# A two-layer graph network on one core: TensorE's edge stages with three signals a group

## The chip, the cores and the metric

The kernel runs on one core of one Trainium2 chip. The metric is the device time of one execution in microseconds (us), the median of several runs. TensorE is called PE here, VectorE DVE, ScalarE ACT, GpSimd POOL and SyncE SP.

## The reference

`x` holds 100,000 nodes of 96 features, `src` and `dst` the ends of 50,000 edges (sorted by `dst`), `edge_attr` 32 features an edge. Two layers of the same shape run one after the other, and the result is added to `x` and normalised.

```python
def _egnn_conv(x, src, dst, edge_attr, W_msg, W_edge, W_root, b):
    msg = x[src] @ W_msg + edge_attr @ W_edge
    agg = jax.ops.segment_max(msg, dst, num_segments=x.shape[0])
    agg = jnp.where(jnp.isneginf(agg), 0.0, agg)
    return agg + x @ W_root + b
...
c1 = jax.nn.leaky_relu(_egnn_conv(X, src, dst, edge_attr, W1_msg, W1_edge, W1_root, b1))
c2 = jax.nn.leaky_relu(_egnn_conv(c1, src, dst, edge_attr, W2_msg, W2_edge, W2_root, b2))
...
x = _layernorm(x + c2)
```

## The kernel before, in words

The kernel has four stages: the edge stage of layer 0, its merge, the edge stage of layer 1, its merge. The change touches the two edge stages alone. Each engine runs its own instructions in the order in which its function writes them; semaphores hold the engines together, and no scheduler moves anything.

An edge stage does two things side by side. **Edges** come in 98 groups of 512 (`NE` = 98). POOL gathers the source rows of a group with four indirect transfers (L357), SP loads the edge features and one row of the keep mask. PE turns the four blocks (L414, into `et_ps`) and spreads the keep row over 96 partitions with one matmul (L419, `keep_ps`); ACT copies both out. PE then makes the messages (L425, one matmul of 512 columns, `em_ps`), DVE runs the segmented maximum over them (`scan`, L820), PE turns the result back (L433, `eb_ps`) and DVE stores it (`hold_chunks`, L827).

**Nodes** come in 98 units of 1,024 (`NU` = 98, `UB` = 8 blocks of 128), and each unit is worked on in two halves, the node groups (`NG` = 196, `C` = 4 blocks). PE turns a half (`turn_nodes`, L445, one of the two banks of `nt_ps`), ACT copies it to one of four slots of `nodes_t` (L591; in layer 1 it scales it, L593, and DVE takes the maximum with the unscaled copy in PSUM, L810: the leaky relu). PE multiplies it with the root weights (`root_of`, L454, one of two banks of `no_ps`) when two further halves have been turned (`LAG` = 2), and DVE (L838, layer 0) or ACT (L601, layer 1) reads the product for the store to `root`.

In layer 1 each edge group has two halves beside it. In layer 0 the nodes begin at group 13 (`NODES_AT`), so that 85 groups share 196 halves: two or three each. On PE an edge group is: the turn of the next group's edges and its keep row, a half turned, the messages, a root product, the previous group turned back, then another half turned and another root product.

PE signals after each of these steps with a semaphore of its own: `turned`, `keep_full`, `nt_full`, `em_full`, `no_full`, `eb_full`. `nt_done` counts the halves that are ready in `nodes_t`, `root_read` those read out of `no_ps`, `scanned` and `held` the edge groups past scan and store. The gathers and the loads wait for `turned` of the group four before (`EDGE_RING` = 4).

## Time and profile before

| | before |
|---|---|
| median of 3 runs | 2095.88 us (2093.12 to 2096.26) |
| profiled execution, its own time | 2097.07 us |
| its span, first to last instruction | 2095.1 us |
| PE busy, share of the span | 1662.0 us, 79% |
| DVE busy | 1315.8 us, 63% |
| POOL busy | 1248.7 us, 60% |
| ACT busy | 1070.2 us, 51% |
| mean granted PE clock, share of full speed | 0.926 |

The edge stages lie at about 25 to 543 us (layer 0) and 993 to 1498 us (layer 1), the merges behind each. A busy share is an average over stages with different limits, so the rows below are read stage by stage. An fp32 matmul shows as two instructions of PE (two passes), an fp32 transpose as one: the eight root products of a unit are 16 passes.

### The profile page before, as it was taken

Reading aid. Unit: us, or ns where it says so; the run is one execution under the profiler, and the core shown is the slowest. Engines: PE = TensorE matmul, PEld = TensorE weight load, DVE = VectorE, ACT = ScalarE, POOL = GpSimd, SP = SyncE. Lnnn points to the kernel's source line nnn. Section 1 sums busy time; section 2 is a strip of 40 time slices with the busy share of each in tenths; the row PEclk is TensorE's granted clock in tenths of the full one; section 3 lists DMA queues with packets and bytes.
Section 4 is the critical chain, followed back from the end, with each engine's and each line's share of the span. In section 5 each row is a group of like instructions: output and inputs, shape, how many; then the busy total and the mean of one; then the engine's idle time right before and its main releaser. Section 6 shows DMA issues by size and latency. Waiting matters only on the chain.

```text
span 2095.1 us, 38070 instructions
## 1 busy us (share of the span) xinstructions
PE 1662.0 (79%) x11634; PEld 1399.7 (67%) x11634; DVE 1315.8 (63%) x2435; ACT 1070.2 (51%) x2403; POOL 1248.7 (60%) x1307
## 2 busy tenths in 40 slices
PE   4899999999877776676899999999976665566553
PEld 2388888888766666665577787777776555555553
DVE  4465555555544444443577777777468888888786
ACT  2144444444223343443466666666456667667676
POOL 7777777776244444444777777777466444454442
PEclk9799999999999999998899999999999878877886
DMA  4378888878356667675677777777658888888885
GB/s 72 70 199 221 236 224 232 233 219 231 140 186 211 223 235 245 235 243 190 175 211 213 205 219 210 214 210 213 218 167 246 237 229 242 244 237 242 234 237 153
DMA packets 537286, 440.16 MB, mean 210 GB/s; under 512 B 444819, under 2 KB 446170, under 8 KB 537098
## 3 DMA queue, kind: packets, MB, share of 16 engines
q1 hardware_dynamic: 469324, 282.86, 47.5%
q0 software_dynamic: 38032, 77.00, 13.7%
q10 hardware_dynamic: 29742, 77.88, 9.9%
q8 instruction: 107, 1.75, 0.4%
q14 instruction: 81, 0.66, 0.1%
HBM read 264.25 MB, written 173.37 MB: 209 GB/s over the span
## 4 chain that ended last, share of the span: by engine, by line
PE 41%; POOL 19%; DVE 13%; DMA 11%; issue 11%; ACT 4%; ACTq 0%; DVEq 0%; POOLq 0%; SPq 0%
POOL arena L357 17%; PE ps L535 15%; DMA arena<-in_x_dram 10%; PE ps L454 10%; PE ps L445 5%; DVE arena L899 4%; DVE stats L901 4%; PE ps L425 4%; DVE onehot L881 3%; ACT arena L657 2%; PE ps L414 2%; PE ps L433 2%; PE ps L419 2%; DVE arena L896 1%; DMA arena<-nodes,src_perm 1%
## 5 line engine op out<-in xcount | busy, mean ns | idle before, releaser
L535 PE MATMUL ps<-hold,onehot 128*128 x4688 | 664.8, 303 | 336.5 <-POOL onehot L402 185.8
L535 PEld LDWEIGHTS ps<-hold,onehot 128*128 128x128 f32 x4688 | 619.1, 214 | 383.2 <-issue 383.2
L357 POOL DMA_INDIRECT arena<-in_x_dram,src_all x392 | 378.6, 966 | 134.8 <-issue 116.0
L454 PEld LDWEIGHTS ps<-w_root,onehot 97*128 97x128 f32 x3136 | 395.4, 192 | 91.5 <-issue 90.8
L357 POOL DMA_INDIRECT arena<-nodes,src_perm x392 | 370.1, 944 | 128.8 <-issue 127.5
L454 PE MATMUL ps<-w_root,onehot 97*128 97x128 f32 x3136 | 413.7, 275 | 0.0
L820 DVE TENSOR_TENSOR_SCAN arena<-keep,arena,ps 96x512 f32<-96x512 bf16 x196 | 248.5, 1268 | 169.6 <-PE ps L425 168.8
L881 DVE TENSOR_TENSOR onehot<-count,rel 128x1024 f32<-128x1024 bf16 x147 | 195.6, 1341 | 243.4 <-PE ps L535 131.7
L402 POOL CAST onehot<-keep 128x1024 f32<-128x1024 uint8 x147 | 208.7, 1420 | 232.6 <-ACT ps L639 180.2
L657 ACT COPY arena<-ps 128x384 f32<-128x384 f32 x392 | 159.4, 492 | 339.9 <-PE ps L535 323.5
L373 POOL CAST arena<-onehot 128x1024 uint8<-128x1024 f32 x147 | 170.7, 1170 | 232.7 <-DVE onehot L881 232.0
L445 PE MATMUL ps<-ident,arena 128*96 128x128 f32 x1568 | 244.2, 278 | 0.0
L675 ACT ACTIVATE arena<-arena,small 128x96 f32<-128x96 f32 x588 | 216.3, 468 | 0.5 <-DVE small L915 0.5
L425 PE MATMUL ps<-arena,w_edge 128*96 128x512 f32 x392 | 209.7, 618 | 4.2 <-DVE arena L820 3.8
L591 ACT COPY onehot<-ps 96x512 f32<-96x512 f32 x196 | 114.9, 586 | 179.1 <-PE ps L445 179.0
L445 PEld LDWEIGHTS ps<-ident,arena 128*96 128x96 f32 x1568 | 162.4, 126 | 42.8 <-issue 42.7
L639 ACT COPY ps<-arena 128x384 f32<-128x384 f32 x392 | 171.4, 516 | 17.9 <-PE ps L522 17.9
L414 PE MATMUL ps<-ident,arena 128*128 128x128 f32 (+1 forms) x784 | 125.6, 284 | 63.8 <-DMA arena<-nodes,src_perm 29.6
L601 ACT COPY arena<-ps 128x384 f32<-128x384 f32 x196 | 93.9, 479 | 128.2 <-PE ps L454 127.3
L810 DVE TENSOR_TENSOR onehot<-ps,onehot 96x512 f32<-96x512 f32 x196 | 134.6, 687 | 33.7 <-ACT onehot L593 28.9
L414 PEld LDWEIGHTS ps<-ident,arena 128*128 128x128 f32 (+1 forms) x784 | 93.2, 146 | 73.9 <-issue 39.2
L838 DVE COPY arena<-ps 128x384 f32<-128x384 f32 x196 | 106.8, 545 | 51.2 <-PE ps L454 50.5
(105 smaller groups left out, 1554.8 us busy)
## 6 DMA issues: line engine op xcount, KB each, us to landing
root<-arena ACTq DMA_DIRECT2D x196, 384.0 KB
arena<-root SPq DMA_DIRECT2D x196, 384.0 KB, 4.2
nodes<-arena SPq DMA_DIRECT2D x49, 768.0 KB, 3.6
arena<-nodes SPq DMA_DIRECT2D x98, 384.0 KB
arena<-in_x_dram SPq DMA_DIRECT2D x97, 384.0 KB
arena<-in_x_dram SPq DMA_DIRECT2D x48, 768.0 KB, 7.3
out_dram<-arena SPq DMA_DIRECT2D x48, 768.0 KB, 4.9
keep<-onehot_bytes POOLq DMA_DIRECT2D x147, 128.0 KB, 3.0
```

The costliest lines, as they stand in the source:

```text
L357: nc.gpsimd.indirect_dma_start(out=gathered[t.ring][0:t.p, i, 0:D], out_offset=None, in_=table_in, in_offset=bass.IndirectOffsetOnAxis(ap= ...
L402: nc.gpsimd.tensor_copy(onehot[:, k % NS, :, :].rearrange("p t n -> p (t n)"), bytes_back[:, k % EDGE_RING, :]).then_inc(grown, 1)
L414: last = nc.tensor.transpose(et_ps[:, r:t.cols:C], gathered[t.ring][0:t.p, r, :], ident[0:t.p, 0:t.p])
L425: nc.tensor.matmul(em_ps[0:D, 0:t.cols], w_edge[:, t.layer, :], edges_t[t.b2][:, 0:t.cols], start=True, stop=True).then_inc(em_full, 1)
L445: last = nc.tensor.transpose(nt_ps[m % 2][0:D, i * P:(i + 1) * P], node_in[u % UNIT_RING][:, at:at + D], ident[:])
L454: last = nc.tensor.matmul(no_ps[m % 2][:, i * P:(i + 1) * P], nodes_t[m % NODE_RING][0:D + 1, i * P:(i + 1) * P], w_root[0:D + 1, layer * ...
L535: nc.tensor.matmul(ps[:, bass.ds(place_at, P)], onehot[:, k % NS, i, :], flat[:, bass.ds(chunks[i % WORDS], P)], start=False, stop=True, s ...
L639: nc.scalar.copy(slot[:, n % RING, :, 0:D], root_in[u % UNIT_RING][:, at:at + C * D].rearrange("p (j d) -> p j d", d=D),).then_inc(seeded[ ...
L657: nc.scalar.copy(nodes_out[s % 3][:, at:at + C * D].rearrange("p (j d) -> p j d", d=D), slot[:, n % RING, :, 0:D],).then_inc(evacuated[lay ...
L675: last = nc.scalar.activation(nodes_out[s % 3][:, at], nodes_out[s % 3][:, at], ACT.Identity, bias=small[:, 5 + 2 * (s % 2), j:j + 1], sca ...
L820: nc.vector.tensor_tensor_scan(msgs[t.b2][0:D, at], keep[0:D, t.b2, at], em_ps[0:D, at], msgs[1 - t.b2][0:D, GE - 1:GE], ALU.min, ALU.max) ...
L881: nc.vector.tensor_tensor(onehot[:, k % NS, 0:n, :], count[:].rearrange("p (a n) -> p a n", a=1).broadcast_to([P, n, P]), rel[:, k * BATCH ...
```

## The change

Every step of the edge stages keeps its arithmetic. PE's steps are put together under three signals. `edges_turned` comes after the keep matmul and covers the turn of the edges too. `roots_and_turn` makes the root products of a whole unit (the one before) and turns the next unit, under `unit_turned`. `messages_and_back` makes the messages and turns the previous group back, under `messaged`. A unit is no longer worked on in halves: `nt_ps` and `no_ps` are one buffer of two banks each, where they were two buffers of one bank, `nodes_t` has two slots of 1,024 columns, and ACT and DVE read a unit with one instruction. `LAG` is gone: the roots of a unit follow directly in the next call. In layer 1 each edge group has one unit; in layer 0, 98 units lie beside 85 groups, so 13 of them have two.

```diff
-NODE_RING = 4
-LAG = 2
+NODE_RING = 2
...
-        nodes_t = [onehot[:, i // 2, i % 2 * C:(i % 2 + 1) * C, :].rearrange("p t n -> p (t n)") for i in range(NODE_RING)]
+        nodes_t = [onehot[:, i, :, :].rearrange("p t n -> p (t n)") for i in range(NODE_RING)]
...
-        et_ps, keep_ps, nt_ps, no_ps, em_ps, eb_ps = bank[0], bank[1], bank[2:4], bank[4:6], bank[6], bank[7]
+        et_ps, keep_ps, nt_ps, no_ps, em_ps, eb_ps = bank[0], bank[1], ps[:, 2 * 512:4 * 512], ps[:, 4 * 512:6 * 512], bank[6], bank[7]
...
-        def node_groups(layer, g):
+        def units(layer, g):

             span = NE - first_nodes[layer]
             at = g - first_nodes[layer]
-            return range(0) if at < 0 else range(at * NG // span, (at + 1) * NG // span)
+            return range(0) if at < 0 else range(at * NU // span, (at + 1) * NU // span)
...
             def load_nodes(layer, u):
                 if u >= UNIT_RING:
-                    sp.wait_ge(nt_full, layer * NG + (u - UNIT_RING + 1) * UG)
+                    sp.wait_ge(unit_turned, turned_by(layer, u - UNIT_RING))
                 to = node_in[u % UNIT_RING]
...
                     last = nc.tensor.transpose(et_ps[:, r:t.cols:C], gathered[t.ring][0:t.p, r, :], ident[0:t.p, 0:t.p])
-                last.then_inc(turned, 1)
                 pe.wait_ge(keep_in[t.b2], DMA * (t.o // 2 + 1))
                 if t.o:
                     pe.wait_ge(kept, t.o)
-                nc.tensor.matmul(keep_ps[0:D, 0:t.cols], ones_row[:], keep[0:1, 2 + t.b2, 0:t.cols], start=True, stop=True).then_inc(keep_full, 1)
...
+                nc.tensor.matmul(keep_ps[0:D, 0:t.cols], ones_row[:], keep[0:1, 2 + t.b2, 0:t.cols], start=True, stop=True).then_inc(edges_turned, 1)
+
+            def roots_and_turn(layer, u):
+
+                if u:
+                    pe.wait_ge(nt_done, layer * NU + u)
+                    if layer * NU + u >= 2:
+                        pe.wait_ge(root_read, layer * NU + u - 1)
+                    for i in range(UB):
+                        last = nc.tensor.matmul(no_ps[:, i * P:(i + 1) * P], nodes_t[(u - 1) % NODE_RING][0:D + 1, i * P:(i + 1) * P],
+                                                w_root[0:D + 1, layer * D:layer * D + P], start=True, stop=True)
+                if u < NU:
                     tails = 1 if N % P and u % UNIT_RING == (NU - 1) % UNIT_RING and (layer or u == NU - 1) else 0
                     pe.wait_ge(block_in[u % UNIT_RING], DMA * (unit_uses(u, layer) + tails))
...
+                    if u == 0 and layer:
+                        pe.wait_ge(nt_done, NU)
+                    for i in range(UB):
+                        last = nc.tensor.transpose(nt_ps[0:D, i * P:(i + 1) * P], node_in[u % UNIT_RING][:, i * D:(i + 1) * D], ident[:])
+                last.then_inc(unit_turned, 1)
+
+            def messages_and_back(layer, g):
+
+                if layer * NE + g:
+                    pe.wait_ge(scanned, layer * NE + g)
+                if g < NE:
+                    t = EdgeGroup(layer, g)
+                    pe.wait_ge(et_done, t.o + 1)
+                    last = nc.tensor.matmul(em_ps[0:D, 0:t.cols], w_edge[:, layer, :], edges_t[t.b2][:, 0:t.cols], start=True, stop=True)
+                if g:
+                    t = EdgeGroup(layer, g - 1)
+                    if t.o:
+                        pe.wait_ge(held, t.o)
+                    for c, n in t.chunks:
+                        last = nc.tensor.transpose(eb_ps[0:n, c * D:(c + 1) * D], msgs[t.b2][0:D, c * P:c * P + n], ident[0:D, 0:D])
+                last.then_inc(messaged, 1)

...
             def edge_phase(layer):
                 pe.wait_ge(ones_set, layer + 1)
-                turned_n, rooted = 0, 0
                 turn_edges(EdgeGroup(layer, 0))
                 for g in range(NE):
-                    t = EdgeGroup(layer, g)
                     if g + 1 < NE:
                         turn_edges(EdgeGroup(layer, g + 1))
-                    groups = node_groups(layer, g)
-                    if layer == 0 and turned_n == 0 and groups:
-                        pe.wait_ge(merged_off, 2)
-                    for i, n in enumerate(groups):
-                        turn_nodes(layer, n)
-                        turned_n += 1
-                        if i == 0:
-                            messages(t)
-                        if turned_n > LAG:
-                            root_of(layer, rooted)
-                            rooted += 1
-                        if i == 0 and g:
-                            turn_back(EdgeGroup(layer, g - 1))
-                    if not groups:
-                        messages(t)
-                        if g:
-                            turn_back(EdgeGroup(layer, g - 1))
+                    for u in units(layer, g):
+                        if layer == 0 and u == 0:
+                            pe.wait_ge(merged_off, 2)
+                        roots_and_turn(layer, u)
+                    messages_and_back(layer, g)
                     if layer == 0 and g in (TABLES_AT, TABLES_AT + 1):
                         tables(g - TABLES_AT)
-                while rooted < NG:
-                    root_of(layer, rooted)
-                    rooted += 1
-                turn_back(EdgeGroup(layer, NE - 1))
+                roots_and_turn(layer, NU)
...
-            def read_nodes(layer, n):
-                m = layer * NG + n
-                act.wait_ge(nt_full, m + 1)
-                if m >= NODE_RING:
-                    act.wait_ge(no_full, m - NODE_RING + 1)
-                if m == NG:
+            def read_nodes(layer, u):
+                act.wait_ge(unit_turned, turned_by(layer, u))
+                if layer and u == 0:
...
-            def read_root(n):
-                m, u = NG + n, n // UG
-                act.wait_ge(no_full, m + 1)
-                if n % UG == 0:
-                    act.wait_ge(root_stored[u % UNIT_RING], DMA * (unit_uses(u, 1) - 1))
-                at = n % UG * C * D
-                nc.scalar.copy(root_out[u % UNIT_RING][:, at:at + C * D].rearrange("p (j d) -> p j d", d=D), no_ps[m % 2].rearrange("p (j k) -> p j k", k=P)[:, :, 0:D]).then_inc(root_read, 1)
+            def read_root(u):
+                act.wait_ge(unit_turned, turned_by(1, u + 1))
+                act.wait_ge(root_stored[u % UNIT_RING], DMA * (unit_uses(u, 1) - 1))
+                nc.scalar.copy(root_out[u % UNIT_RING].rearrange("p (j d) -> p j d", d=D), no_ps.rearrange("p (j k) -> p j k", k=P)[:, :, 0:D]).then_inc(root_read, 1)
...
-            def leaky_nodes(n):
-                m = NG + n
-                dve.wait_ge(nt_scaled, n + 1)
-                nc.vector.tensor_tensor(nodes_t[m % NODE_RING][0:D, :], nt_ps[m % 2][0:D, :], nodes_t[m % NODE_RING][0:D, :], ALU.max).then_inc(nt_done, 1)
+            def leaky_nodes(u):
+                dve.wait_ge(nt_scaled, u + 1)
+                to = nodes_t[u % NODE_RING][0:D, :]
+                nc.vector.tensor_tensor(to, nt_ps[0:D, :], to, ALU.max).then_inc(nt_done, 1)
...
             def scan(t):
-                dve.wait_ge(em_full, t.o + 1)
+                dve.wait_ge(messaged, messaged_by(t.layer, t.g))
                 dve.wait_ge(kept, t.o + 1)
-                if t.o >= 2:
-                    dve.wait_ge(eb_full, t.o - 1)
                 if t.o:
                     dve.wait_ge(scanned, t.o)
...
             def hold_chunks(t):
-                dve.wait_ge(eb_full, t.o + 1)
+                dve.wait_ge(messaged, messaged_by(t.layer, t.g + 1))
...
+            def read_root(u):
+                dve.wait_ge(unit_turned, turned_by(0, u + 1))
+                if u >= UNIT_RING:
                     dve.wait_ge(root_stored[u % UNIT_RING], DMA * (u // UNIT_RING))
-                at = n % UG * C * D
-                nc.vector.tensor_copy(root_out[u % UNIT_RING][:, at:at + C * D].rearrange("p (j d) -> p j d", d=D), no_ps[n % 2].rearrange("p (j k) -> p j k", k=P)[:, :, 0:D]).then_inc(root_read, 1)
+                nc.vector.tensor_copy(root_out[u % UNIT_RING].rearrange("p (j d) -> p j d", d=D), no_ps.rearrange("p (j k) -> p j k", k=P)[:, :, 0:D]).then_inc(root_read, 1)

...
             def edge_phase(layer):
-                taken, rooted = 0, 0
                 if layer == 1:
                     leaky_edges(EdgeGroup(layer, 0))
                 for g in range(NE):
-                    t = EdgeGroup(layer, g)
                     if layer == 1 and g + 1 < NE:
                         leaky_edges(EdgeGroup(layer, g + 1))
-                    groups = node_groups(layer, g)
-                    for i, n in enumerate(groups):
+                    for u in units(layer, g):
                         if layer == 1:
-                            leaky_nodes(n)
-                        taken += 1
-                        if i == 0:
-                            scan(t)
-                        if taken > LAG:
-                            if layer == 0:
-                                read_root(rooted)
-                            rooted += 1
-                        if i == 0 and g:
-                            hold_chunks(EdgeGroup(layer, g - 1))
-                    if not groups:
-                        scan(t)
-                        if g:
-                            hold_chunks(EdgeGroup(layer, g - 1))
+                            leaky_nodes(u)
+                        elif u:
+                            read_root(u - 1)
+                    scan(EdgeGroup(layer, g))
+                    if g:
+                        hold_chunks(EdgeGroup(layer, g - 1))
                     if layer == 0:
                         for piece in pieces.get(g, ()):
                             piece()
-                while layer == 0 and rooted < NG:
-                    read_root(rooted)
-                    rooted += 1
+                if layer == 0:
+                    read_root(NU - 1)
```

The instructions of PE in the middle of layer 1, for one edge group. Before (L414 turns edges, L419 is the keep row, L445 the turn of nodes, L425 the messages, L454 the root products, L433 the way back):

```order
L414 MATMUL ps<-ident,arena 128x128 x4
L419 MATMUL ps<-keep,ones_row 96x512
L445 MATMUL ps<-ident,arena 96x128 x4
L425 MATMUL ps<-arena,w_edge 96x512
L454 MATMUL ps<-w_root,onehot 128x128 x4
L433 MATMUL ps<-ident,arena 128x96 x4
L445 MATMUL ps<-ident,arena 96x128 x4
L454 MATMUL ps<-w_root,onehot 128x128 x4
```

And now (L421 edges, L425 the keep row, L434 the root products, L442 the turn of nodes, L452 the messages, L458 the way back):

```order
L421 MATMUL ps<-ident,arena 128x128 x4
L425 MATMUL ps<-keep,ones_row 96x512
L434 MATMUL ps<-w_root,onehot 128x128 x8
L442 MATMUL ps<-ident,arena 96x128 x8
L452 MATMUL ps<-arena,w_edge 96x512
L458 MATMUL ps<-ident,arena 128x96 x4
```

The root products moved from behind the messages to ahead of the turn, the messages and the way back moved to the end, and between the turn of a unit and its root products only L452, L458, L421 and L425 are left.

One of the 13 groups of layer 0 with two units, on PE, from the keep row on. Such a group had three halves before:

```order
L419 MATMUL ps<-keep,ones_row 96x512
L445 MATMUL ps<-ident,arena 96x128 x4
L425 MATMUL ps<-arena,w_edge 96x512
L454 MATMUL ps<-w_root,onehot 128x128 x4
L433 MATMUL ps<-ident,arena 128x96 x4
L445 MATMUL ps<-ident,arena 96x128 x4
L454 MATMUL ps<-w_root,onehot 128x128 x4
L445 MATMUL ps<-ident,arena 96x128 x4
L454 MATMUL ps<-w_root,onehot 128x128 x4
```

Now:

```order
L425 MATMUL ps<-keep,ones_row 96x512
L434 MATMUL ps<-w_root,onehot 128x128 x8
L442 MATMUL ps<-ident,arena 96x128 x8
L434 MATMUL ps<-w_root,onehot 128x128 x8
L442 MATMUL ps<-ident,arena 96x128 x8
L452 MATMUL ps<-arena,w_edge 96x512
L458 MATMUL ps<-ident,arena 128x96 x4
```

Between the turn of the first unit (L442) and its own root products (the second L434) nothing is left on PE.

DVE in the middle of layer 1, for one edge group, before:

```order
L805 TENSOR_TENSOR arena<-ps,arena 128x512 [waits scaled]
L810 TENSOR_TENSOR onehot<-ps,onehot 96x512 [waits nt_scaled]
L820 SCALAR_TENSOR_TENSOR arena<-keep,arena,ps 96x512 [waits eb_full,scanned,kept,em_full]
L827 COPY hold<-ps 128x384 [waits eb_full]
L810 TENSOR_TENSOR onehot<-ps,onehot 96x512 [waits nt_scaled]
```

And now (L781 edges, L786 nodes, L794 scan, L801 store, and the next group's edges):

```order
L781 TENSOR_TENSOR arena<-ps,arena 128x512 [waits scaled]
L786 TENSOR_TENSOR onehot<-ps,onehot 96x1024 [waits nt_scaled]
L794 SCALAR_TENSOR_TENSOR arena<-keep,arena,ps 96x512 [waits scanned,kept,messaged]
L801 COPY hold<-ps 128x384 [waits messaged]
L781 TENSOR_TENSOR arena<-ps,arena 128x512 [waits scaled]
```

Two maxima of 512 columns became one of 1,024, ahead of the scan. ACT's part likewise: it reads 96x1024 where it read 96x512 twice.

## Rows read from the trace of the kernel before

**Rows 1.** Stretches: length, busy us of PE, PEld, DVE, ACT, POOL, PE clock, DMA, GB/s

```profile
110.00:530.00 420.00, 420.00 (x3143) 347.02 (x3142) 240.43 (x361) 187.41 (x349) 299.88 (x318) 1.00 0.79 224
...
1030.00:1490.00 460.00, 446.09 (x3220) 357.10 (x3219) 340.10 (x461) 292.27 (x552) 342.67 (x363) 1.00 0.74 209
```

**Rows 2.** The chain that ended last, by line, from 110 to 540 us

```profile
by line: PE ps L454 40.0%; PE ps L445 22.2%; PE ps L425 16.5%; PE ps L414 8.3%; PE ps L419 6.5%; PE ps L433 6.5%
```

**Rows 3.** The same chain in layer 1: one gather at 1300 us

```profile
1299.97 0.94 POOL arena L357
1300.91 0.30 issue
```

**Rows 4.** The chain in layer 0: start us, us, what

```profile
302.59 0.44 PE ps L414 x4
303.03 0.34 PE ps L419
303.37 0.57 PE ps L445 x4
303.94 0.86 PE ps L425 x2
304.80 0.89 PE ps L454 x8
305.69 0.33 PE ps L433 x4
306.02 0.44 PE ps L445 x4
```

**Rows 5.** Groups in layer 1: count | busy us, mean ns | idle before, releaser

```profile
L810 DVE TENSOR_TENSOR onehot<-ps,onehot 96x512 f32<-96x512 f32 x193 | 132.5, 687 | 32.7 <-ACT onehot L593 27.9
L820 DVE TENSOR_TENSOR_SCAN arena<-keep,arena,ps 96x512 f32<-96x512 bf16 x97 | 122.9, 1267 | 0.8 <-PE ps L425 0.8
...
L593 ACT ACTIVATE onehot<-ps 96x512 f32<-96x512 f32 x193 | 115.1, 597 | 30.2 <-PE ps L445 30.2
...
L805 DVE TENSOR_TENSOR arena<-ps,arena 128x512 f32<-128x512 f32 x97 | 67.0, 691 | 108.7 <-ACT arena L576 108.7
L576 ACT ACTIVATE arena<-ps,slopes 128x512 f32<-128x512 f32 x97 | 66.8, 689 | 37.2 <-PE ps L414 35.6 <-ACT arena L601 0.8 <-issue 0.2
...
L576 ACT ACTIVATE arena<-ps,slopes 128x336 f32<-128x336 f32 x1 | 0.5, 543 | 0.0
L805 DVE TENSOR_TENSOR arena<-ps,arena 128x336 f32<-128x336 f32 x1 | 0.5, 506 | 0.6 <-ACT arena L576 0.6
```

**Rows 6.** A group in layer 0, columns as in Rows 5

```profile
L838 DVE COPY arena<-ps 128x384 f32<-128x384 f32 x188 | 102.4, 544 | 48.3 <-PE ps L454 47.5 <-issue 0.7
```

**Rows 7.** Timeline at 1301 us: start us, us, engine, line, instruction

```profile
1301.24 0.60 PE L445 MATMUL ps<-ident,arena 128*96 128x128 f32 x4
...
1301.88 0.59 ACT L593 ACTIVATE onehot<-ps 96x512 f32<-96x512 f32 x1 [0.29 <-PE ps L445]
...
1302.51 0.69 DVE L810 TENSOR_TENSOR onehot<-ps,onehot 96x512 f32<-96x512 f32 x1
```

**Rows 8.** The chain where PE waited for DVE, at 107 us

```profile
106.50 1.29 DVE arena L820
107.79 0.14 issue
107.93 1.07 PE ps L425 x2
```

**Rows 9.** The first node turn of layer 1, in the timeline

```profile
1007.11 1.09 PE L445 MATMUL ps<-ident,arena 128*96 128x128 f32 x4
```

**Rows 10.** The end of layer 1's edge stage, in the chain

```profile
1497.98 7.15 PE ps L522 x16
```

**Rows 11.** Two neighbouring stretches of the first merge, columns as in Rows 1

```profile
590.00:600.00 10.00, 7.15 (x58) 6.40 (x56) 4.05 (x4) 1.60 (x4) 4.89 (x6) 1.00 0.64 212
600.00:610.00 10.00, 7.10 (x47) 6.73 (x48) 3.30 (x3) 3.24 (x8) 4.20 (x5) 0.86 0.61 211
```

More of the change, by code:

```diff
@@ L446, in turn_nodes @@
-                last.then_inc(nt_full, 1)
-            def root_of(layer, n):
-                m = layer * NG + n
-                pe.wait_ge(nt_done, m + 1)
-                if m >= 2:
-                    pe.wait_ge(root_read, m - 1)
-                for i in range(C):
-                    last = nc.tensor.matmul(no_ps[m % 2][:, i * P:(i + 1) * P], nodes_t[m % NODE_RING][0:D + 1, i * P:(i + 1) * P],
-                                            w_root[0:D + 1, layer * D:layer * D + P], start=True, stop=True)
-                last.then_inc(no_full, 1)
+                    if u == 0 and layer:
+                        pe.wait_ge(nt_done, NU)
@@ L612, in edge_phase @@
                     if g + 1 < NE:
                         read_edges(EdgeGroup(layer, g + 1))
-                    for n in node_groups(layer, g):
-                        read_nodes(layer, n)
-                        taken += 1
-                        if taken > LAG:
-                            if layer == 1:
-                                read_root(rooted)
-                            rooted += 1
-                    while (stored + 1) * UG <= before:
+                    for u in units(layer, g):
+                        read_nodes(layer, u)
+                        if layer == 1 and u:
+                            read_root(u - 1)
@@ L622, in edge_phase @@
+                    while stored + 2 < units(layer, g).stop:
                         store_root(layer, stored)
                         stored += 1
-                while rooted < NG:
-                    if layer == 1:
-                        read_root(rooted)
-                    rooted += 1
+                if layer == 1:
+                    read_root(NU - 1)
                 while stored < NU:
```

95 lines of the change are left out of this document (35 added, 60 removed).

## The prediction

> **What bounds the kernel now.** I read the busy time of the edge stages by stretch first, then the chain that ended last within each, and last the durations by form. In layer 0 PE is busy for all of 420 us [rows 1] and every piece of the chain is a step of PE [rows 2]: PE sets that stage. One edge group with two halves costs, from one turn of edges to the next, 0.44 + 0.34 + 0.57 + 0.86 + 0.89 + 0.33 + 0.44 and a second 0.89, that is 4.76 us [rows 4]; each half more adds 0.44 + 0.89. Of 196 halves 26 are more than two a group, so the 85 groups with nodes are worth 85 x 4.76 + 26 x 1.33 = 439 us. In layer 1 the chain runs through POOL: 0.94 us of a gather and 0.30 us to the next [rows 3], some 1.25 us with rounding, times 4 gathers is 5.0 us a group. There PE needs the same 4.76 us, so it has 0.24 us a group to spare and is still busy for 446 of 460 us [rows 1]. Whatever makes PE's round in layer 1 longer than 5.0 us makes POOL wait for it, through the ring of four.
>
> **The change part by part.**
>
> *PE's own work.* No pass goes or comes: 16 passes of roots, 8 node turns, 5 + 2 + 4 others a group, 4.76 us as before. Three signals in place of six save PE nothing that I can find: at the junctions from messages to roots to way back to node turn the pieces of the chain follow one another without a gap [rows 4]. The one junction that costs something is the one behind the keep row, where the node turn takes 0.57 us instead of 0.44 [rows 4]; the keep row stays where it is, with other fp32 work behind it. I take 0.
>
> *Later signals.* The turn of edges is reported 0.34 us later (the keep row), the messages 0.33 us later (the way back) [rows 4]. POOL and SP wait for the first, ACT's copy too. The cover is the ring: a gather's slot is needed four groups, some 20 us, later; in layer 1 PE will be the late one (below), so POOL is ahead. The copied edges are read by the messages of the next round. Without that cover it would be 0.34 us a group, 33 us a layer. Behind the later messages stand scan (1.27 us [rows 5]) and the store; PE asks for that scan only after 0.44 + 0.34 + 0.13 + 1.78 + 0.88 = 3.57 us of other steps, so it stays hidden. Taken as 0.
>
> *One node buffer where there were two.* This is the cost. `roots_and_turn(u + 1)` waits for `nt_done` of unit u, whose turn ended in the call before, and everything of PE is queued behind that wait: the roots, the turn, the messages and so DVE's scan. I need the duration of reads 1,024 columns wide, which the trace does not show. ACT takes 543 ns for 336 columns and 689 ns for 512, 0.83 ns a column; DVE 506 and 691 ns, 1.05 ns a column [rows 5]. So ACT's 597 ns becomes 597 + 512 x 0.83 = 1.02 us and DVE's 687 ns becomes 687 + 512 x 1.05 = 1.23 us. The other bound is that a wide read costs two narrow ones: 1.19 and 1.37 us. I take the first pair, since the columns of one instruction have been measured at that slope; the second is a rival. That the slope falls beyond 512 columns I leave out: on each engine it is a clock per column.
> The Trainium skill (Perfetto Trace Analysis, Optimizing Scalar/DVE Operations) puts the fixed part of a PSUM access at about 51 ns on ACT and 125 ns on DVE, which is all that joining two would save. By an estimate from that page the pair would be 1.14 and 1.25 us, the round below 0.14 us longer and the whole time about 2158 us; the rows of 336 and 512 columns give larger fixed parts, and decide. The same section says that where these engines are not saturated but leave gaps on others, breaking instructions up may finish work sooner, which speaks against this change.
>
> *Layer 1, the round.* Let a unit's turn end at 0. ACT starts 0.04 later (1301.24 + 0.60 to 1301.88), DVE 0.04 after ACT (1301.88 + 0.59 to 1302.51) [rows 7], PE 0.14 after DVE [rows 8]: nt_done reaches PE at 0.04 + 1.02 + 0.04 + 1.23 + 0.14 = 2.47 us. Meanwhile PE has messages, way back, edges and keep row: 0.86 + 0.33 + 0.44 + 0.34 + 0.13 = 2.10 us, less the 0.16 by which the last turn's end (0.60 for four, 0.44 start to start [rows 4, 7]) lags its issue: it stands still for about 0.53 us. Then 1.78 of roots and 0.88 + 0.16 of turn: the round is 2.47 + 2.82 = 5.29 us against 5.0. DVE is free when it must be: the previous scan, store and the edges' maximum (1.27 [rows 5], 0.54 for a copy of this shape [rows 6], 0.69) follow the last nodes' maximum and end near 4.9 us, and the next wanted start is 5.29 + 1.10. The root read on ACT comes behind its node read and ends near 1.9 us, ahead of 2.47.
> The stage starts as now: the first node turn begins at 1007.11, four blocks taking 1.09 us at the low clock [rows 9], eight about 1.97, so it ends at 1009.1. 97 rounds later it is 1009.1 + 97 x 5.29 = 1522.2. Behind it: 2.47, roots 1.78 + 0.16, ACT's root read of 768 columns (about 0.8), two handovers of 0.04 and 0.1: 5.4 us. The merge begins at 1527.6 instead of 1497.98 [rows 10]: **+29.6 us**. SP may now load the first roots for the merge only after these products; the 7.15 us in which PE primes the banks [rows 10] hide it.
>
> *Layer 0.* ACT's copy makes nt_done by itself: 0.04 + 1.02 + 0.14 = 1.20 us, inside the 2.10 us of a group with one unit, so no wait there. In the 13 groups with two units nothing stands between the turn and its roots: PE waits 1.20 + 0.16 = 1.36 us, **+17.7 us** for 13. DVE's read of the earlier roots, 544 ns [rows 6] + 384 x 1.05 = 0.95 us, runs beside it and is shorter. PE sets this stage, so all of it counts. The end has one wide root read and a short wait instead of staggered halves, about **+0.9 us**.
>
> *Sum.* 17.7 + 0.9 + 29.6 = 48.2 us on the profiled execution's 2097.07 us: 2145.3. That execution lies 1.2 us above the median of the three runs, so a median of **2144 us**, +2.3%.
>
> **The rivals.** What a measurement can tell from no change here is about 0.2%, 4 us.
> - *Forecast, 2144 us* (2128 to 2160 for handovers 0.08 us shorter or longer a round, 8 us, as much again for the wide reads). Chance 0.70.
> - *Layer 1 stays with POOL.* If ACT's and DVE's parts together are 0.3 us shorter than I make them, the round fits into 5.0 us, and only layer 0 and a tail of 2 us remain: 2095.9 + 20.6 = 2116 us. Against it: both slopes are a clock a column. 0.08.
> - *A wide read costs two narrow ones.* The round is 0.17 + 0.14 = 0.31 us longer, 97 x 0.31 = 30 us, and each of the 13 waits by 0.17, 2 us: 2176 us. For it: no read in the trace crosses from one bank into another. 0.08.
> - *The clock falls.* With a regular standstill PE is busy for 4.76 of 5.29 us, 90%. In the merge it ran at a granted clock of 1.00 with 7.15 us busy of 10, and at 0.86 with 7.10 of 10 [rows 11]: mostly far from it, but the longer waits of 1.36 us may do it. At 0.86 the 2.82 us of PE in the round become 3.28: 97 x 0.46 = 45 us, 2189 us. 0.08.
> By the Trainium skill (TensorE: Matmul & The Clock Gate, A second HAM failure mode) PE that idles briefly while it cycles through PSUM banks sees its clock go back and forth; the trace shows the clock of 1.00 at far lower shares.
> - *Faster.* A junction with a signal costs PE something after all, hidden within passes. Two junctions a group go (roots to way back, node turn to roots) and a third loses its cost. At the 0.13 us of the keep row's junction [rows 4] that is 85 x 0.39 = 33 us in layer 0, against the 18.6 us above, and if PE's part of the round shrinks by 0.39 us as well, layer 1 falls under 5.0: 2095.9 + 18.6 - 33 = 2081 us. It decides from 18.6 / 255 = 0.07 us a junction. Against it: pieces that touch. 0.03.
> - *Nothing moves*, signals and waits cancelling within 4 us: 0.03.
>
> **How the numbers follow.** The likeliest is 2144. From 2120 to 2180 lie nearly all of the forecast's cases and the two-narrow-reads case; left out are the case with POOL, the clock and the last two, 0.22 together; a slight fall of the clock would still lie inside, so about 0.8 is held. Faster by over 0.2% 0.04, within 0.2% 0.03, slower 0.93.
>
> **What would show it.** In the new trace ACT's node read of 96x1024 should take 1.02 us and DVE's 1.23. PE's root products should show idle time ahead of them released by DVE's nodes line in layer 1, near 0.5 us each 97 times, and by ACT's in layer 0, 13 times near 1.2 us. Gathers in layer 1 should wait for PE, the edge groups stand 5.29 us apart instead of 5.0. Both merges keep their lengths. I am wrong if the wide reads are much off the slope, if the clock in the edge stages drops under 1.00, or if PE's steps between signals become shorter.

## The result and the profile after

The changed kernel takes 2147.08 us (median of 8 runs, 2143.54 to 2151.3) beside 2096.59 us for the kernel before on the same chips: a ratio of 1.0239, 95% interval 1.0226 to 1.0253. The forecast was 2144 us. The profiled execution has a span of 2145.1 us against 2095.1.

First the stretches of the changed kernel that answer to [rows 1], with the same columns (length, busy us of PE, PEld, DVE, ACT, POOL, then the granted clock, DMA share, GB/s):

```profile
110.00:530.00 420.00, 406.30 (x2984) 330.84 (x2983) 221.44 (x254) 175.32 (x244) 296.28 (x314) 1.00 0.76 214
1030.00:1490.00 460.00, 425.78 (x3036) 336.60 (x3035) 299.86 (x348) 258.07 (x347) 337.13 (x358) 1.00 0.70 198
```

The granted clock is 1.00 in both, so the loss does not come from a slower PE. In 460 us of layer 1 PE does 3036 instructions where it did 3220, and is busy for 426 us where it was busy for 446: it waits. In 420 us of layer 0 it does 2984 where it did 3143.

The chain that ended last, by engine and by line, over the whole span of the changed kernel:

```profile
PE 51%; DVE 19%; DMA 11%; ACT 8%; issue 6%; POOL 4%; ACTq 0%; DVEq 0%; POOLq 0%; SPq 0%
PE ps L434 18%; PE ps L522 15%; DMA arena<-in_x_dram 10%; PE ps L442 8%; DVE onehot L786 6%; ACT onehot L578 5%; DVE stats L861 4%; DVE arena L859 4%; PE ps L452 4%; DVE onehot L841 3%; POOL arena L364 2%; PE ps L421 2%; ACT arena L633 2%; 
```

POOL's gathers have nearly left it (4%, where they were 17%), and the node reads of ACT (L578) and DVE (L786) are new in it. Here is one round of the chain in layer 1 (start us, us, what), which answers to [rows 3]:

```profile
1300.57 1.03 ACT onehot L578
1301.60 0.02 issue
1301.63 1.23 DVE onehot L786
1302.86 0.04 issue
1302.90 2.05 PE ps L434 x16
1304.95 0.89 PE ps L442 x8
1305.85 0.02 issue
1305.87 1.03 ACT onehot L578
```

From one node read to the next it is 5.30 us, and the round contains nothing but ACT's read of the turned unit, DVE's maximum, the root products and the next turn. PE's messages, way back, edges and keep row run beside ACT and DVE and are hidden. The waits of layer 1, from 1030 to 1500 us (engine, line, released by: us in total, times, longest):

```profile
PEld ps L434 <- DVE onehot L786: 61.5, 89, 0.8
...
PE ps L434 <- DVE onehot L786: 34.8, 88, 0.5
...
POOL arena L364 <- PE ps L425: 19.8, 35, 0.6
```

PE stands still ahead of the root products of every unit, 0.40 us a time, and POOL now waits for PE, 35 times. In layer 0 the waits lie in the groups with two units. The last of them, in the chain at the end of that stage:

```profile
554.61 1.98 PE ps L434 x16
556.59 0.89 PE ps L442 x8
557.48 0.02 issue
557.50 1.02 ACT onehot L576
558.52 0.09 issue
558.61 2.02 PE ps L434 x16
```

PE turned a unit until 557.48 and begins the next root products at 558.61; no work of PE lies between. From 110 to 540 us this wait is counted 12 times (13.7 us in total, 1.1 the longest); the 13th is the one above:

```profile
PE ps L434 <- ACT onehot L576: 13.7, 12, 1.1
```

The traces also give where each stage ends. The first merge began at 543.37 us before and at 566.14 now, 22.8 us later. From the first turn of edges to the second merge layer 1 took 495.2 us (1002.82 to 1497.98) and takes 525.7 now (1023.77 to 1549.42), 30.5 us more. The merges are 1.8 and 1.4 us shorter. Together that is the 50 us.

### The profile page after: what moved, and what is told of

Its sections match the earlier page's. It is cut to its first block, busy times and chain, and to the rows that moved or that the text cites. A ratio compares the mean times of both kernels' runs of the same rounds, so it can differ in the third digit from the quotient of the medians.

```text
span 2145.1 us, 36228 instructions
## 1 busy us (share of the span) xinstructions
PE 1675.7 (78%) x11634; PEld 1399.8 (65%) x11634; DVE 1283.4 (60%) x2235; ACT 1045.1 (49%) x2109; POOL 1249.4 (58%) x1307
## 3 DMA queue, kind: packets, MB, share of 16 engines
q8 instruction: 105, 1.72, 0.3%
## 4 chain that ended last, share of the span: by engine, by line
PE 51%; DVE 19%; DMA 11%; ACT 8%; issue 6%; POOL 4%; ACTq 0%; DVEq 0%; POOLq 0%; SPq 0%
PE ps L434 18%; PE ps L522 15%; DMA arena<-in_x_dram 10%; PE ps L442 8%; DVE onehot L786 6%; ACT onehot L578 5%; DVE stats L861 4%; DVE arena L859 4%; PE ps L452 4%; DVE onehot L841 3%; POOL arena L364 2%; PE ps L421 2%; ACT arena L633 2%; PE ps L425 1%; PE ps L458 1%
## 5 line engine op out<-in xcount | busy, mean ns | idle before, releaser
L434 PE MATMUL ps<-w_root,onehot 97*128 97x128 f32 x3136 | 401.7, 281 | 55.7 <-DVE onehot L786 40.5
L434 PEld LDWEIGHTS ps<-w_root,onehot 97*128 97x128 f32 x3136 | 364.8, 192 | 106.5 <-DVE onehot L786 69.5
L633 ACT COPY arena<-ps 128x384 f32<-128x384 f32 x392 | 159.4, 493 | 338.6 <-PE ps L522 322.5
L794 DVE TENSOR_TENSOR_SCAN arena<-keep,arena,ps 96x512 f32<-96x512 bf16 x196 | 248.5, 1268 | 55.9 <-PE ps L458 34.7
L786 DVE TENSOR_TENSOR onehot<-ps,onehot 96x1024 f32<-96x1024 f32 x98 | 119.6, 1221 | 181.2 <-ACT onehot L578 181.2
L810 DVE COPY arena<-ps 128x768 f32<-128x768 f32 x98 | 93.8, 957 | 195.2 <-PE ps L442 194.2
L452 PE MATMUL ps<-arena,w_edge 128*96 128x512 f32 x392 | 208.0, 613 | 2.8 <-DVE arena L794 2.8
L442 PE MATMUL ps<-ident,arena 128*96 128x128 f32 x1568 | 204.5, 273 | 0.0
L576 ACT COPY onehot<-ps 96x1024 f32<-96x1024 f32 x98 | 98.8, 1008 | 185.9 <-PE ps L442 185.9
L442 PEld LDWEIGHTS ps<-ident,arena 128*96 128x96 f32 x1568 | 175.9, 127 | 0.7 <-issue 0.7
L458 PEld LDWEIGHTS ps<-ident,arena 96*128 96x128 f32 (+1 forms) x782 | 89.9, 144 | 111.3 <-issue 109.2
L421 PE MATMUL ps<-ident,arena 128*128 128x128 f32 (+1 forms) x784 | 123.5, 281 | 48.6 <-DMA arena<-in_edge_attr_dram 20.6
L578 ACT ACTIVATE onehot<-ps 96x1024 f32<-96x1024 f32 x98 | 100.1, 1021 | 121.3 <-PE ps L442 120.1
```

The source lines that it names most:

```text
L434: last = nc.tensor.matmul(no_ps[:, i * P:(i + 1) * P], nodes_t[(u - 1) % NODE_RING][0:D + 1, i * P:(i + 1) * P], w_root[0:D + 1, layer * D ...
L442: last = nc.tensor.transpose(nt_ps[0:D, i * P:(i + 1) * P], node_in[u % UNIT_RING][:, i * D:(i + 1) * D], ident[:])
L452: last = nc.tensor.matmul(em_ps[0:D, 0:t.cols], w_edge[:, layer, :], edges_t[t.b2][:, 0:t.cols], start=True, stop=True)
L578: nc.scalar.activation(to, of, ACT.Copy, scale=SLOPE).then_inc(nt_scaled, 1)
L633: nc.scalar.copy(nodes_out[s % 3][:, at:at + C * D].rearrange("p (j d) -> p j d", d=D), slot[:, n % RING, :, 0:D],).then_inc(evacuated[lay ...
L786: nc.vector.tensor_tensor(to, nt_ps[0:D, :], to, ALU.max).then_inc(nt_done, 1)
```

## The experiments

Every run's stage ends come from its trace. The fourth column is the first merge and layer 1's edge stage together; the fifth is that edge stage alone, from its first turn of edges to the second merge. The first merge varies between 457.6 and 461.4 us from trace to trace, so layer 1 is read from the fifth.

| run | median us | first merge begins | from there to the second | of it, layer 1's edge stage |
|---|---|---|---|---|
| before | 2096 to 2098 | 543.37 | 954.6 | 495.2 |
| changed | 2147.08 | 566.14 | 983.3 | 525.7 |
| k1_signals | 2096.76 | 543.98 | 954.1 | 495.0 |
| k2_halves | 2119.77 | 565.38 | 958.3 | 497.7 |
| k3_between | 2138.60 | 555.63 | 985.0 | 526.7 |
| k4_both | 2111.83 | 555.22 | 957.0 | 497.5 |
| k7_keepfirst | 2141.80 | 560.46 | 984.3 | 525.4 |
| k9_rootfirst | 2223.30 | 564.18 | 1062.0 | 602.3 |
| k10_lag | 2129.12 | 568.39 | 960.8 | 500.0 |
| k13_roots_signal | 2116.05 | 554.90 | 960.1 | 499.5 |
| k5_spread | 2083.98 | 528.72 | 955.7 | 497.7 |
| k8_before_spread | 2076.42 | 523.15 | 952.5 | 494.1 |
| k11_lag_spread | 2091.01 | 531.57 | 960.9 | 499.5 |
| k12_lag_spread_keep | 2089.54 | 530.15 | 958.1 | 499.2 |

My theory was that the loss is PE waiting for the readers of the node buffers, in layer 1 in each round, in layer 0 in the groups with two units (the doubled groups). It had two rivals: the signals' later place costs time, or a single buffer costs time in every group, whatever the order.

**k1_signals: the signals alone.** The kernel before, in which edges and keep row, and messages and way back, go under one signal each: four signals in place of six. The nodes stay as they were, so the third joining, root products and node turn, is not in this run.

```diff
-                last.then_inc(turned, 1)
...
-                nc.tensor.matmul(keep_ps[0:D, 0:t.cols], ones_row[:], keep[0:1, 2 + t.b2, 0:t.cols], start=True, stop=True).then_inc(keep_full, 1)
+                nc.tensor.matmul(keep_ps[0:D, 0:t.cols], ones_row[:], keep[0:1, 2 + t.b2, 0:t.cols], start=True, stop=True).then_inc(turned, 1)
...
                         if i == 0:
-                            messages(t)
+                            messages_and_back(layer, g)
```

> The kernel before with only the signals put together: edges and keep row under one, messages and way back under one; nodes still in halves with two buffers each and two halves of lag. If the loss comes from the node buffer and the missing lag, this is the kernel before: 2096 us within 4, PE's edge group in layer 0 at 4.76 us plus halves, no wait of PE for ACT or DVE. If later signals cost (0.34 us for the edges, 0.33 us for the messages), a part of the 50 us shows here: up to 33 us a layer, 2130 us or more.

2096.76 us, ratio 0.9997 (0.9986 to 1.0009). The stages end where they did within 0.6 us. So these two later signals cost nothing, and two signals fewer win nothing: the whole 50 us lie with the node work. That closes the first rival for these two, and also the rival by which fewer signals would have made the kernel faster.

**k2_halves: layer 1's reads in two halves.**

```diff
-                    nc.scalar.activation(to, of, ACT.Copy, scale=SLOPE).then_inc(nt_scaled, 1)
+                    for h in (slice(0, GE), slice(GE, 2 * GE)):
+                        nc.scalar.activation(to[:, h], of[:, h], ACT.Copy, scale=SLOPE).then_inc(nt_scaled, 1)
...
+                for i, h in enumerate((slice(0, GE), slice(GE, 2 * GE))):
+                    dve.wait_ge(nt_scaled, 2 * u + i + 1)
+                    last = nc.vector.tensor_tensor(to[:, h], nt_ps[0:D, h], to[:, h], ALU.max)
+                last.then_inc(nt_done, 1)
```

> The changed kernel, with ACT and DVE reading a unit of layer 1 in two halves, so that DVE's first half runs beside ACT's second; PE and its three signals as changed. If the round of layer 1 is the chain turn, ACT, DVE, roots, nt_done comes at 0.04 + 0.60 + 0.60 + 0.04 + 0.69 + 0.04 = 2.0 us instead of 2.35, PE's round falls under 5.0 and POOL's gathers set it again: layer 1 shorter by 28 us, 2119 us in all, layer 0 as it was. If the missing second buffer or the signals cost in another way, the round stays near 5.3 and the time at 2147 us.

2119.77 us. The single buffer, the order on PE and the three signals are the changed kernel's, and still layer 1's edge stage gives back 28 us (525.7 to 497.7) and layer 0 nothing. In its timeline (start us, us, engine, line) stand ACT's two halves, and DVE's two under one row:

```profile
1304.04 0.59 ACT L579 ACTIVATE onehot<-ps 96x512 f32<-96x512 f32 x1 [1.22 <-PE ps L442]
1304.53 0.58 ACT L579 ACTIVATE onehot<-ps 96x512 f32<-96x512 f32 x1
1304.66 1.28 DVE L788 TENSOR_TENSOR onehot<-ps,onehot 96x512 f32<-96x512 f32 x2 [1.41 <-ACT onehot L579]
```

DVE ends 1.90 us after ACT began, where the changed kernel has 2.29 (1300.57 to 1302.86). The chain is back with POOL, whose four gathers and the steps between them make 5.0 us a group:

```profile
1299.82 0.94 POOL arena L364
1300.77 0.30 issue
```

**k9_rootfirst: the chain made longer.** ACT reads the earlier root products ahead of the node turn.

```diff
                     for u in units(layer, g):
-                        read_nodes(layer, u)
                         if layer == 1 and u:
                             read_root(u - 1)
+                        read_nodes(layer, u)
```

> The changed kernel, with ACT reading the root products of the earlier unit ahead of the node turn in layer 1, instead of behind it. The arithmetic is the same. If layer 1's round is the chain turn, ACT, DVE, roots, it grows by ACT's root read, 0.79 us: 97 x 0.79 = 77 us, 2224 us, with 6.1 us a group. If the round is held by anything else (the late messages, DVE's order), part of that is hidden: under 2190 us.

2223.30 us, 76 above the changed kernel. One round of its chain:

```profile
1103.73 0.33 ACT arena L583
1104.07 0.36 issue
1104.43 1.03 ACT onehot L578
1105.46 0.02 issue
1105.48 1.23 DVE onehot L786
1106.71 0.04 issue
1106.76 2.05 PE ps L434 x16
1108.81 0.89 PE ps L442 x8
1109.70 0.02 issue
1109.72 0.34 ACT arena L583
```

The round is 5.99 us, the changed kernel's 5.30 and 0.69 of a read that takes 0.80: 97 x 0.69 = 67 us. Some 5 of the remaining 9 us are PE's clock: six of the later rounds contain a fall of it and take 6.84 to 6.87 us, where the changed kernel's layer 1 has none after its first turn (the last section has the rows). The other 4 are open. With k2 this brackets the theory from both sides: what is taken from the chain turn, ACT, DVE, roots or put into it is the change of the time, until POOL's 5.0 us are reached.

**k3_between: something to do in the doubled groups.** Messages and way back come behind the first unit; DVE's scan likewise.

```diff
-                    for u in units(layer, g):
+                    for i, u in enumerate(units(layer, g)):
                         if layer == 0 and u == 0:
                             pe.wait_ge(merged_off, 2)
                         roots_and_turn(layer, u)
-                    messages_and_back(layer, g)
+                        if i == 0:
+                            messages_and_back(layer, g)
...
```

> The changed kernel, with messages and way back (and DVE's scan and store) put behind the first unit of an edge group instead of behind the last; only the 13 groups of layer 0 with two units differ. If PE's standstill there is the cost, 0.86 + 0.33 us of work fills 1.29 us of wait, 13 times: 2147 - 15 = 2132 us, and idle of PE for ACT in layer 0 nearly gone. If the node buffer costs in every group of layer 0, at most 2 us are won: 2145 us.

2138.60 us; layer 0 ends 10.5 us earlier, not 15. Its chain in the first doubled group, from the second unit on:

```profile
134.93 0.67 PE ps L434 x6
135.60 0.89 PE ps L442 x8
136.49 0.02 issue
136.51 1.02 ACT onehot L579
137.53 0.09 issue
137.62 2.02 PE ps L434 x16
```

I had filled one wait and not looked at the next. Behind the second unit the messages are now missing, and edges and keep row (0.44 + 0.34 us) do not cover the 1.13 us from the turn's end to the next root products; PE's idle time there is 0.36 us in the timeline, 0.38 by my sum. Of 1.29 us about 0.1 stays behind the first unit and 0.38 appears behind the second, by an estimate from these rows: 0.81 x 13 = 10.5 us, which is what was measured.

**k4_both: k2 and k3 together.**

> Both edits together, three signals and wide buffers kept. If the two costs are all there is and they add up: 2147 - 28 - 15 = 2104 us, which leaves some 8 us above the kernel before: 0.06 us a group with one unit behind the keep row in layer 0 (5 us) and the longer tails (3 us). If there is a further cost of three signals, it stays above 2110 us; if none, it meets 2096 us.

2111.83 us, ratio 1.0071 (1.0044 to 1.0098). The two edits add up (8.5 + 27.3 = 35.8 us from the two runs, 35.3 measured); it is 8 us above my number, nearly all of it because k3 gives 8.5 us where I had said 15. In layer 0 12 us remain: 13 x 0.48 us of the waits just named, the junction below, and the end.

**k7_keepfirst: the junction behind the keep row.** A junction is the place where one step of PE follows another. In the changed kernel's chain of layer 0 the sixteen passes of roots behind the keep row take 1.98 us. Here the keep row goes ahead of the edge turns.

```diff
+                nc.tensor.matmul(keep_ps[0:D, 0:t.cols], ones_row[:], keep[0:1, 2 + t.b2, 0:t.cols], start=True, stop=True)
                 for r in range(C):
                     last = nc.tensor.transpose(et_ps[:, r:t.cols:C], gathered[t.ring][0:t.p, r, :], ident[0:t.p, 0:t.p])
...
-                nc.tensor.matmul(keep_ps[0:D, 0:t.cols], ones_row[:], keep[0:1, 2 + t.b2, 0:t.cols], start=True, stop=True).then_inc(edges_turned, 1)
+                last.then_inc(edges_turned, 1)
```

> The changed kernel, with the keep row's matmul ahead of the four edge turns instead of behind them. The sixteen passes of roots take 1.98 us in the chain of layer 0 where 16 x 0.111 = 1.78 were forecast, while node turns behind the keep row took 0.13 more before. If the gap belongs to fp32 passes with a moving operand behind the bf16 matmul, the roots fall to 1.78 and the edge turns rise from 0.44 to 0.57: 0.07 us a group, 6 us in layer 0, none in layer 1, 2141 us. If it belongs to the roots' own wait for nt_done, they stay at 1.98 and the edge turns rise too: 2147 us or up to 13 more.

Its chain (L423 keep row, L425 edges, L435 roots):

```profile
305.74 0.34 PE ps L423
306.08 0.59 PE ps L425 x4
306.67 1.79 PE ps L435 x16
```

The roots fall from 1.98 to 1.79, the edge turns rise from 0.44 to 0.59: whatever stands behind the keep row pays, 0.15 us as four turns and 0.20 as roots. Why it pays no run shows. Layer 0 ends 5.7 us earlier and the median is 5.3 us lower, 2141.80, though the profiled execution of this kernel took 2147.92 (its second merge is 5 us longer); the 5 us are seen in the trace's stage and only just in the times.

**k10_lag: one unit of lag.** The roots of the unit two before, then the turn, under the one signal.

```diff
-                if u:
-                    pe.wait_ge(nt_done, layer * NU + u)
+                if u >= 2:
+                    pe.wait_ge(nt_done, layer * NU + u - 1)
...
-                        last = nc.tensor.matmul(no_ps[:, i * P:(i + 1) * P], nodes_t[(u - 1) % NODE_RING][0:D + 1, i * P:(i + 1) * P],
+                        last = nc.tensor.matmul(no_ps[:, i * P:(i + 1) * P], nodes_t[u % NODE_RING][0:D + 1, i * P:(i + 1) * P],
```

> The changed kernel with one unit of lag: a call makes the root products of the unit two before, and then turns the next unit, under the same one signal. Single buffers, wide reads and three signals stay. If the loss comes from the roots following their own turn too soon, 1.78 to 1.98 us of roots now lie between a turn and the next wait for nt_done, besides the 2.1 us of edge work: more than the 2.35 us of the chain, so layer 1 goes back to POOL's 5.0 us a group; in layer 0 the roots cover the 1.3 us of the 13 doubled groups. 2147 - 28 - 15 = 2104 us. If the loss is the missing second bank buffer as such, each turn still waits for its reader and the time stays above 2130 us.

2129.12 us, between the two outcomes. Layer 1's edge stage gives back 25.7 us (525.7 to 500.0): there the order was the cost, and the single buffer costs nothing in the rounds. The 5 us that stay above the kernel before lie behind the last turn of edges (16.4 us to the merge where it was 10.9). Layer 0 gives back nothing. Its waits from 110 to 540 us still read

```profile
PE ps L434 <- ACT onehot L577: 13.7, 12, 1.1
```

and its timeline shows both readers, DVE's of the root products and ACT's of the turned unit, beginning at the one signal:

```profile
141.49 0.96 DVE L812 COPY arena<-ps 128x768 f32<-128x768 f32 x1 [1.91 <-PE ps L442]
141.49 1.01 ACT L577 COPY onehot<-ps 96x1024 f32<-96x1024 f32 x1 [1.74 <-PE ps L442]
```

The label names ACT, the later by 0.05 us. But with the lag the roots need only a unit that ACT has long copied; what they also need is `no_ps`, read by DVE. I had overlooked that wait.

**k13_roots_signal: the roots' own signal.** The run k10_lag, with the root products signalled ahead of the turn; the lines are shown against k10_lag.

```diff
+                    last.then_inc(no_full, 1)
...
-                dve.wait_ge(unit_turned, turned_by(0, u + 2))
+                dve.wait_ge(no_full, u + 1)
```

> The run k10_lag with the root products under a signal of their own again, ahead of the turn of the next unit; the single buffers, wide reads and the lag of one unit stay. In k10_lag PE still stood still for 1.1 us in each of the 13 doubled groups of layer 0, and the copy of ACT and the root read of DVE both began at the one signal after the turn. If PE waited there for the root read (one buffer, read only after the joint signal), DVE now starts 0.9 us earlier and the wait is gone or under 0.2 us: 2129 - 14 = 2115 us. If PE waited for ACT's node copy (as the trace's label says), nothing changes: 2129 us.

2116.05 us; layer 0 ends 13.5 us earlier. It was DVE's read, and the label was wrong. The root read now begins while PE still turns, and what is left of the wait is 0.27 us a time. In its chain:

```profile
130.24 0.97 DVE arena L813
131.21 0.14 issue
131.34 2.02 PE ps L434 x16
```

So here one joint signal does cost, because it holds back the reader of a buffer of which there is one. In the changed kernel ACT's copy (557.50 + 1.01 us) and DVE's root read (557.50 + 0.96) end within 0.05 us of each other in the doubled groups, and with handovers of 0.09 us (ACT to PE, in k3) and 0.14 (DVE to PE, in k13) both reach PE 1.10 us after they began. So removing one of the two waits alone should not show; k10 is that case for ACT's. The other case, DVE's read early and no lag, was not run.

**k5_spread and k8_before_spread: the nodes spread.** In all kernels so far layer 0's nodes begin at group 13, behind the tables that use their banks. Here they take groups 0 to 9 as well, on top of k4 and of the kernel before; PE drains the banks before it makes the tables.

```diff
+            where = [i for i in range(NE) if layer or not TABLES_AT <= i < NODES_AT]
...
+                    pe.wait_ge(nt_done, before_tables)
+                    pe.wait_ge(root_read, before_tables - 1)
```

> The run k4_both (three signals, wide buffers, layer 1's reads in halves, messages behind the first unit), and the node units of layer 0 spread over groups 0 to 9 and 13 to 97 instead of 13 to 97: 95 groups for 98 units, 3 of them with two. If layer 0 is set by PE because 98 units lie beside 85 groups, its rate falls to 4.82 us a group, under POOL's 5.0, and the stage ends at about 5.5 us (first gather) + 98 x 5.0 + 10 for the tail and the stalls at the tables, some 15 more for the slow first groups: 520 us instead of 556: 2112 - 35 = 2077 us. If the second buffer's loss still holds PE in layer 0, or DVE's table work is hit by the nodes, the gain is under 15 us: 2097 us or more.

> The kernel before (halves, two buffers, six signals) with the nodes of layer 0 spread over groups 0 to 9 and 13 to 97. If PE sets layer 0 by its amount of work in 85 groups, the stage ends near 520 us instead of 543: 2097 - 23 = 2074 us. If the stage is held by something else, nothing is won: 2097 us. If three signals are worth anything once PE has time to spare, the run with them is the faster of the two; I expect them within 5 us.

2083.98 us (ratio 0.9930, 0.9906 to 0.9953) and 2076.42 us (0.9901, 0.9873 to 0.9929). Both beat both kernels, the first by 7 us less than I had said. Layer 0 ends at 528.7 and 523.2 us: it was set by the amount of PE's work in 85 groups, as [rows 2, 4] said. Six signals and halves stay ahead of three and wide buffers by 7.6 us, more than the 5 that I had allowed.

**k11_lag_spread and k12_lag_spread_keep.** The run k10_lag with the nodes spread in the same way, and that run with the keep row ahead of the edge turns.

> The run k10_lag with the nodes of layer 0 spread over groups 0 to 9 and 13 to 97. PE's groups of 4.82 us lie under POOL's 5.0 in both layers, so the form of the node work should no longer show: within 5 us of the kernel before with the same spread, 2076 to 2081 us. If single buffers or wide reads cost something even then (tails, stalls at the tables), above 2084 us.

> The run k11_lag_spread with the keep row's matmul ahead of the edge turns, which takes 0.04 to 0.06 us a group from PE. PE no longer sets either edge stage, so nothing should be won: the same as k11_lag_spread within 4 us. If PE still sets a part of layer 0, up to 5 us less.

2091.01 us (0.9966, 0.9953 to 0.9978) and 2089.54 us (0.9962, 0.9948 to 0.9976). The first is a miss: k11 stays 14.6 us above k8. Its premise does not hold in layer 0. The shares of the chain from 110 to 500 us, first of k8 and then of k11:

```profile
by line: POOL arena L361 35.6%; PE ps L458 19.9%; issue 11.5%; PE ps L449 11.1%; PE ps L429 9.2%; PE ps L418 4.7%; PE ps L423 3.6%; PE ps L437 3.6%; DMA arena<-in_x_dram,src_all 1.0%
by line: PE ps L438 41.4%; PE ps L446 18.2%; PE ps L456 17.4%; PE ps L425 8.9%; PE ps L429 6.9%; PE ps L462 6.7%; ACT onehot L583 0.5%; issue 0.1%
```

The first 13 groups, with the tables, take some 80 us in both runs, more than 13 x 5.0. After them PE's groups take 4.83 us in k11, and PE does not catch up with POOL before the stage ends; at the 4.77 of k8 it does in part (at the 4.78 of k12 POOL has 9.4% of that chain). This is worth little, though: up to the last turn of edges k11 is only 1.5 us behind k8. By the stage ends 8.4 us lie in layer 0, and 6.9 of them come behind that turn (19.5 us to the merge against 12.6); 8.4 more lie between the merges, 5.5 of them behind layer 1's last turn of edges (16.4 against 10.9) and 3.1 in the first merge itself. So the tails make most of it. There two calls of `roots_and_turn` follow one another, each with its roots and a wide read that no other work covers; in k5, which has one call there, the tails are 16.3 and 13.9 us. The start of layer 1 adds nothing. The second run moved by 1.5 us, within what was expected.

## Why the prediction was right

- *What bounds the stages.* Right: PE in layer 0, POOL in layer 1 with little to spare. k2 meets POOL's limit again once the round is short enough, and k8 shortens layer 0 by giving PE more groups for the same work.
- *PE's work and the signals taken at nothing.* Right for the joint signals of edges and keep row and of messages and way back (k1). Not quite for the junction behind the keep row: I kept 0.13 us, and it is 0.20 when roots stand there; the changed kernel's PE needs 4.82 us a group, not 4.76. That is 85 x 0.06 = 5 us of layer 0, the largest missing term.
- *Wide reads.* 1.02 and 1.23 us forecast, 1.021 and 1.221 measured (and 0.95 forecast, 0.957 measured for DVE's root read). The rival with two narrow reads is out: one instruction over two banks lies on the slope of the narrow ones, 1.021 us where 597 ns + 512 x 0.83 ns gives 1.022. Joining two reads saved 0.17 us on ACT (2 x 597 - 1021 ns) and 0.15 on DVE (2 x 687 - 1221). The Trainium skill (Perfetto Trace Analysis, Optimizing Scalar/DVE Operations) gives its 51 and 125 ns as engine-busy times and says that the latency in a profile is about twice as long, which my estimate from it left out; neither reading meets these savings, and the measurement decides.
- *The round of layer 1.* 5.29 us forecast, 5.30 measured, and that close a number is in part luck, since two errors cancel: the handover from DVE to PE is 0.04 us, not 0.14, and roots and turn take 2.05 + 0.89 = 2.94 us in the chain, not 2.82. PE's standstill is 0.40 us as the trace counts it, not 0.53. For the layer +29.6 us were forecast and 30.5 measured.
- *The doubled groups.* 1.36 us forecast, 1.29 measured (1.13 us from the turn's end plus the 0.16 by which that end lags): 16.8 us for 13. I gave ACT's copy as the reason and called DVE's root read shorter. It is shorter by 0.05 us only, and k10 with k13 show that DVE's alone is enough to keep the wait; that ACT's alone would be is argued from the two ends, not shown.
- *Layer 0 in all.* +18.6 us forecast, 22.8 measured: the 5 us of the junction, less 0.9 of the doubled groups. So this part was too low.
- *The clock.* It stayed at 1.00, as the forecast's case had it, in layer 0 too with its standstills of 1.14 us. In k9, with a standstill of 1.09 us in each round, it fell in six.
- *Merges.* Unchanged within 2 us.

## What to carry to other kernels

Joining steps under one signal was free here as long as no reader of a single buffer waited behind it (k1 against k13); look for the buffer's reader, not for the signal's cost. Before a second buffer is given up, add up the round from a buffer's producer through its readers and back, and compare it with what bounds the stage now: here 5.3 against 5.0 us, 97 times. A wait for several semaphores may carry the wrong name in a profile when two of them come within a few hundredths of a microsecond; an edit that moves one of them tells which it was. And an engine with spare time in one stretch and none in another (13 groups without node work) was worth more than any joining: spreading the work gave 21 us.

## What the hardware showed unasked

Instructions on ACT begin before the record of the one ahead ends: halves of 0.59 us start 0.49 us apart (k2), and a read of 0.80 us delays the next by 0.70 (k9).

The granted clock fell in one of these runs where a shorter round had kept it. With 0.40 us of standstill in each round of 5.30 the changed kernel's layer 1 shows 1.00 from 1030 to 1490 us. With 1.09 us in each round of 5.99, k9 kept it in most rounds; but between 1040 and 1520 us, in which 80 rounds ran, it shows 5 turns of eight blocks at 1.72 us in place of 0.89, about twice as long, as at the lower of the two levels, 1.2 GHz. The length of one standstill does not tell it by itself: the 13 of 1.14 us in the changed kernel's layer 0 stand in stretches at 1.00. What else differs these runs do not separate. Around one of the falls, by stretches of 2 us (the clock is the third number from the end):

```profile
1298.00:1300.00 2.00, 1.55 (x13) 1.55 (x14) 2.00 (x4) 0.47 (x2) 1.52 (x2) 1.00 0.66 169
1300.00:1302.00 2.00, 2.00 (x13) 1.92 (x12) 0.63 (x2) 0.20 (x1) 1.56 (x2) 0.58 0.58 140
1302.00:1304.00 2.00, 2.00 (x7) 0.83 (x6) 0.00 (x0) 1.69 (x2) 0.33 (x1) 0.57 0.49 175
```
